# State-space stage of an eight-layer network: a head's cosines and sines spread by products in opposite row halves of TensorE, and the per-head work issued in another order

## The chip, the core and the metric

The kernel runs on one core of a Trainium2 chip. Its engines are TensorE (PE: matrix products, with PEld its weight loads), VectorE (DVE), ScalarE (ACT), GpSimd (POOL) and SyncE (SP, which issues most transfers). Each engine works through a queue of its own in program order, and semaphores hold an instruction until what it needs is there. The metric is device time of the whole kernel in microseconds (us), smaller is better.

## What is computed

The kernel is a network of four layers, each an attention-like block and a feed-forward block. Only the attention-like block of the last layer, a state-space block over 8 sequences ("batches" below) of 512 positions, is touched. The reference, cut to it:

```python
theta = jnp.cumsum(angles[:, :, None, :] * dt[..., None], axis=1)
Bn = _rmsnorm(Bg, B_norm_w); Cn = _rmsnorm(Cg, C_norm_w)
K = _rope(Bn[:, :, None, :] + B_bias, theta)      # x1*cos - x2*sin, x1*sin + x2*cos, rest unchanged
Q = _rope(Cn[:, :, None, :] + C_bias, theta)
...
decay = jnp.exp(ell[:, :, :, None, :] - ell[:, :, None, :, :])   # masked to be causal
S1 = jnp.einsum('bcihn,bcjhn->bcijh', Qc, Kc) * g1c[...] * decay
S2 = jnp.einsum('bcihn,bcjhn->bcijh', Qc, Kpc) * g2c[...] * decay
y_intra = einsum(S1, xc) + einsum(S2, xpc)
...
y = y + D[None, None, :, None] * x
y = y * jax.nn.silu(z)
return y.reshape(b, L, D_INNER) @ W_out
```

Four heads; the angle `theta` differs by head (32 angles each, 4 x 32 = 128 rows), and K and Q of a head are 128 rows, of which the first 64 are turned.

## The kernel before, in words

`ssm_phase` is the last stage of the program. It writes one instruction list per engine by hand (`sp`, `pe`, `act`, `g`, `v`), with a loop over the batches `i` in each and the heads `h` inside. There is no planner: the order of the lines is the order of the queue, and `wait_ge` on named semaphores ties the queues together. All tiles hold float32, 128 partitions by 512 positions unless said. TensorE's results stand in `ps`, eight banks of 512 columns.

For one batch: TensorE projects the angles (`angles`, bank 7), the two gates (`first_gate`, `second_gate`, bank 7), keys and queries (`keys_and_queries`, banks 3 and 4), the means of their squares (`means`) and a row-swapped copy of keys and queries (`turned` on `pe`, banks 0 and 1). VectorE multiplies the angles by the step and sums them along the sequence (`add_angles`), brings them to within one turn by five small operations (`one_turn`); ScalarE takes Sin and, by way of Abs, the cosine of them (tile `th`: row set 0 the angle, 1 the cosine less one, 2 the sine). ScalarE turns the means into reciprocal roots (Ln, then Exp, each behind a load of its table), VectorE applies them (`normed`, `turned_normed`).

Then per head `h`: `spread(h)` on TensorE copies the head's 32 cosines and sines to the 64 turned rows by two products with 0/1 matrices (banks 3 and 4); ScalarE adds the bias (`biased(h)`, tile `tb`); VectorE forms the two addends of K and Q (`prepare(h)`, semaphore `t2`); POOL adds them (`turned(i, h)` on `g`, tile `kq`); TensorE forms Q K (`products(h)`, four products of 512, 384, 256 and 128 columns). ScalarE makes the decays (`dec`, seven Exp per head), POOL weighs their diagonal blocks (`weighed(i, h)`, four operations of 128 columns), VectorE multiplies the products by them (`weigh(h)`), and TensorE sums over the values (`outputs((0, 1))`, `outputs((2, 3))`, two heads at a time in opposite column halves). At the end of a batch VectorE multiplies by the gate (`y`, semaphore `yz`), TensorE projects the values of the next batch (four products into banks 5 and 6, semaphore `pj2`), ScalarE copies them to `xt`, TensorE applies W_out (`out`), VectorE gates once more (`finish`) and adds to the running sum (`add`).

POOL also prepares, ahead of a batch, `low` (`fallen`, four operations of 512 columns) and `mm` (`steps`, eight of 512 columns). A product of float32 stands as two passes in the trace, so `spread(h)` is four PE rows and `products(h)` eight.

Of the kernel before, what the change touches and what calls it, by code (L numbers as in the profile page):

```python
# [12 lines left out]
ALU = mybir.AluOpType  # L13
ACT = mybir.ActivationFunctionType
AX = mybir.AxisListType

B, T, C = 8, 512, 128
# [3369 lines left out]
def ssm_phase(nc, K, out_to):  # L3387
# [3 lines left out]
    H = 4  # L3391
# [3 lines left out]
    with Stage(nc, K, at_once=True) as ctx:  # L3395
# [12 lines left out]
        y = sb("y", 2, T)  # L3408
# [26 lines left out]
        def _(pe):  # L3435
# [21 lines left out]
            def angles(i):  # L3457
                if i >= 2:
                    pe.wait_ge(S["s"], i - 1)
                if i:  # L3460
                    pe.wait_ge(S["z1sb"], i)
                project(i, 7, W("in")[:, 768:896]).then_inc(S["ang"], 1)

            def first_gate(i):
                pe.wait_ge(S["at"], i + 1)
                project(i, 7, W("in")[:, 0:128]).then_inc(S["z0"], 1)
# [5 lines left out]
            def out(i):  # L3472

                pe.wait_ge(S["yz"], i + 1)
                pe.wait_ge(S["z1sb"], min(i + 2, B))
                for n in range(2):
                    last = pe.matmul(ps[:, 7, :], W("out")[:, n * C:(n + 1) * C], y[:, n, :],
                                     start=(n == 0), stop=(n == 1))
                last.then_inc(S["sps"], 1)

            def turn(i):
                def spread(h):

                    if h:
                        pe.wait_ge(HD["t2"][h - 1], i + 1)
                    for n in range(2):
                        last = pe.matmul(ps[:, 3 + n, :], cst(("spread", "spread_sin")[n])[:, h * 128:(h + 1) * 128],  # L3487
                                         th[:, 1 + n, :],
                                         start=True, stop=True)
                    last.then_inc(HD["cps"][h], 1)  # L3490

                pe.wait_ge(S["yz"], i)
                for j in range(NB):
# [3 lines left out]
                last.then_inc(S["pj2"], 1)  # L3497
                pe.wait_ge(S["norm"], i + 1)
                pe.wait_ge(S["cosm"], i + 1)
                pe.wait_ge(S["sin"], i + 1)  # L3500
                spread(0)
                if i:
# [3 lines left out]
                for n in range(2):  # L3506
                    pe.matmul(ps[:, 5 + n, :], dx[:, n * 128:(n + 1) * 128], XN[:, i * T:(i + 1) * T],  # L3507
                              start=True, stop=False, skip_group_check=True)
                if i + 1 < B:
                    angles(i + 1)  # L3510

# [31 lines left out]
                if i + 1 < B:  # L3543
                    first_gate(i + 1)
                    keys_and_queries(i + 1)
                    second_gate(i + 1)
                    means(i + 1)
                outputs((2, 3))
                if i + 1 < B:
# [6 lines left out]
            second_gate(0)  # L3556
            means(0)
            turned(0)
            for i in range(B):
# [4 lines left out]
        def _(act):  # L3564
# [7 lines left out]
            def gates_and_roots(i):  # L3572
                block_gate(i)
                gate(i, 0)
                act.wait_ge(S["clamp"], i + 1)
                act.activation(th[:, 2, :], th[:, 0, :], ACT.Sin).then_inc(S["sin"], 1)
                act.activation(th[:, 1, :], th[:, 0, :], ACT.Abs).then_inc(S["abs"], 1)
# [11 lines left out]
            def turn(i):  # L3589
# [16 lines left out]
                for h in range(H):  # L3606
                    if h + 1 < H:
                        biased(h + 1)

                    act.wait_ge(HD["ell"][h], 16 * (i + 1))  # L3610
                    act.wait_ge(HD["low"][h], i + 1)
                    act.wait_ge(HD["y"][h], i)
                    for jk in range(NB):
# [4 lines left out]
                        if n > 128:  # L3618
                            act.activation(dec[:, h, at + 128:at + n], ellb[:, h, (jk + 1) * 128:T], ACT.Exp,  # L3619
                                           bias=fall)  # L3620
                    last.then_inc(HD["dec"][h], 1)
                if i + 1 < B:
                    gates_and_roots(i + 1)
# [6 lines left out]
        def _(g):  # L3630
# [35 lines left out]
            for i in range(B):  # L3666

                for h in range(H):
                    fallen(i, h)
                for h in range(H):  # L3670
                    steps(i, h)
                for h in range(H):
                    turned(i, h)
                    weighed(i, h)

        @block.vector
        def _(v):
# [51 lines left out]
            def turned_normed(i):  # L3729
# [5 lines left out]
                last.then_inc(S["rot"], 1)  # L3735

            add_angles(0)
            one_turn(0)
            cosines(0)
            for i in range(B):  # L3740
                normed(i)
                turned_normed(i)
# [35 lines left out]
                if i:  # L3778
                    finish(i - 1)
                prepare(1)  # L3780
                if i + 1 < B:
                    add_angles(i + 1)
                weigh(0)
# [7 lines left out]
                if i + 1 < B:  # L3791
                    cosines(i + 1)
                if i:
                    add(i - 1)
                v.wait_ge(HD["y"][H - 1], i + 1)
                v.wait_ge(S["sps"], i)
                v.wait_ge(S["z1sb"], i + 1)
                v.tensor_tensor(y[:], ps[:, 5:7, :], zs[:, i % 2], ALU.mult).then_inc(S["yz"], 1)
            finish(B - 1)
# [146 lines left out]
def const_parts():  # L3946

    i = np.arange(128)
# [19 lines left out]
                                  .astype(np.float32) for h in range(4)], 1),  # L3968
        "spread_sin": np.concatenate([((i[:, None] // 32 == h) & (i[None] < 64) & (i[:, None] % 32 == i[None] % 32))
                                      * np.where(i[None] < 32, -1, 1).astype(np.float32) for h in range(4)], 1),  # L3970
# [147 lines left out]
```

## Time and profile before

| | us |
|---|---|
| median of 3 runs (lowest, highest) | 2903.36 (2899.83, 2909.72) |
| the profiled execution's own time | 2905.23 |
| span of its trace | 2903.4 |
| the state-space stage in it, 2574.2 to 2903.4 | 329.2 |
| one batch of the stage (2747.02 to 2785.02) | 38.0 |

Sums below are made against the profiled execution's 2905.23 us, of which 1.8 us lie outside the span of its trace. Times in rows count from the start of the span; an engine's idle time before a row, with what ended it, stands in square brackets.

### The profile page before, as it was taken

Reading aid. Unit: us, or ns where it says so; the run is one execution under the profiler, and the core shown is the slowest. Engines: PE = TensorE matmul, PEld = TensorE weight load, DVE = VectorE, ACT = ScalarE, POOL = GpSimd, SP = SyncE. Lnnn points to the kernel's source line nnn. Section 1 sums busy time; section 2 is a strip of 40 time slices with the busy share of each in tenths; the row PEclk is TensorE's granted clock in tenths of the full one; section 3 lists DMA queues with packets and bytes.
Section 4 is the critical chain, followed back from the end, with each engine's and each line's share of the span. In section 5 each row is a group of like instructions: output and inputs, shape, how many; then the busy total and the mean of one; then the engine's idle time right before and its main releaser. Section 6 shows DMA issues by size and latency. Waiting matters only on the chain. (4 is left out here: it accounts for less than half of the span.)

```text
span 2903.4 us, 36830 instructions
## 1 busy us (share of the span) xinstructions
PE 2344.3 (81%) x10377; PEld 1041.5 (36%) x10472; DVE 2151.8 (74%) x5906; ACT 1684.0 (58%) x3069; POOL 1036.0 (36%) x1019
## 2 busy tenths in 40 slices
PE   6665378786778989779999989877878888859998
PEld 2211267663343434333333333323331111224443
DVE  6999589995685665566666656678479999667887
ACT  4455344443655656562222268755579999766665
POOL 1332489993244545330000034300030000038886
PEclk8787566777889999989999999999889999979999
DMA  3112675625165655342111123200031111011110
GB/s 133 58 58 73 147 130 104 110 40 147 65 216 108 135 117 110 76 160 63 34 34 38 31 61 101 71 0 0 0 120 44 46 40 45 22 31 37 40 44 26
DMA packets 297801, 211.70 MB, mean 73 GB/s; under 512 B 157640, under 2 KB 262008, under 8 KB 296952
## 3 DMA queue, kind: packets, MB, share of 16 engines
q1 hardware_dynamic: 258992, 189.78, 24.5%
q0 software_dynamic: 20352, 17.05, 4.1%
q10 hardware_dynamic: 18256, 2.52, 0.5%
q8 instruction: 85, 1.39, 0.2%
q14 instruction: 116, 0.95, 0.1%
HBM read 136.24 MB, written 62.52 MB: 68 GB/s over the span
## 5 line engine op out<-in xcount | busy, mean ns | idle before, releaser
L3190 ACT ACTIVATE ca_pw<-ca_ps,ca_mx 128x512 f32<-128x512 f32 x512 | 342.5, 939 | 7.3 <-DVE ca_mx L3226 7.3
L3226 DVE TENSOR_REDUCE ca_mx<-ca_ps 128x1 f32<-128x512 f32 x512 | 311.0, 673 | 0.7 <-PE ca_ps L3157 0.7
L3023 DVE CUSTOM_DVE_ANT_0 mx_sums<-mx_ps,w_w2f 128x384 f32<-128x384 f32 (+3 forms) x512 | 218.0, 486 | 112.7 <-PE mx_ps L2978 111.2
L2966 PE MATMUL gm_ps<-gm_h,w_w2f 128*128 128x512 f32 x512 | 239.0, 607 | 3.1 <-DVE gm_h L3051 3.1
L3190 ACT ACTIVATION_READ_ACCUMULATOR ca_pw<-ca_ps,ca_mx 128x1 f32 x512 | 235.5, 460 | 0.0
L3157 PE MATMUL ca_ps<-qs,ks 128*128 128x512 bf16 x484 | 172.4, 396 | 60.3 <-ACT ca_pw L3190 41.1
L2665 ACT ACTIVATE ta_pw<-ta_ps,w_cst 128x1280 f32<-128x1280 f32 x128 | 167.9, 1321 | 46.1 <-PE ta_ps L2545 32.8
L3095 ACT ACTIVATE gm_h<-gm_ps,w_w2f 128x512 f32<-128x512 f32 x64 | 44.0, 687 | 218.4 <-PE gm_ps L2966 218.4
L2391 ACT ACTIVATE at_pw<-at_ps 128x1280 f32<-128x1280 f32 x128 | 157.1, 1237 | 19.3 <-PE at_ps L2358 19.3
L2797 DVE TENSOR_TENSOR ta_pw<-ta_pw,w_cst 128x384 f32<-128x384 f32 x128 | 70.6, 552 | 131.2 <-ACT ta_pw L2665 102.5
L2710 POOL DMA_INDIRECT Acc<-XN,f_idx x64 | 105.0, 1641 | 162.0 <-DVE XN L2768 147.4
L3167 PE MATMUL ca_o<-ca_pw,ca_vs 128*32 128x512 f32 x1024 | 138.1, 615 | 2.5 <-POOL ca_vs L3201 2.5
L2405 POOL MEMSET at_qs<- 128x1024 uint32 x4 | 3.7, 952 | 379.2 <-POOLq L2875 379.2
L3201 POOL TENSOR_TENSOR ca_vs<-VA,ca_rz 128x64 f32<-128x64 f32 x64 | 18.9, 296 | 329.0 <-DVE ca_rz L3213 329.0
L3157 PEld LDWEIGHTS ca_ps<-qs,ks 128*128 128x128 bf16 x512 | 40.1, 96 | 259.8 <-ACT ca_pw L3190 225.2
L742 DVE TENSOR_REDUCE rs_st<-rs_run 128x32 f32<-128x128 f32 x512 | 122.0, 283 | 14.0 <-ACT XN L767 11.2
L2966 PEld LDWEIGHTS gm_ps<-gm_h,w_w2f 128*128 128x128 f32 x512 | 91.3, 189 | 106.8 <-issue 101.5
L2422 DVE TENSOR_TENSOR at_pw<-at_pw,w_cb_f 128x384 f32<-128x384 f32 x128 | 69.1, 546 | 60.6 <-ACT at_pw L2391 60.6
L640 PE MATMUL ex_hps<-ex_xgt,ex_w 128*128 128x128 f32 x384 | 68.2, 332 | 47.6 <-ACT ex_xgt L790 21.3
L725 DVE TENSOR_TENSOR rs_run<-rs_st,rs_lay 128x96 f32<-128x96 f32 x512 | 105.4, 247 | 0.1
L2414 POOL TENSOR_SCALAR_AFFINE_SELECT at_pw<-at_pw 128x128 f32<-128x128 f32 x128 | 72.5, 567 | 88.1 <-ACT at_pw L2391 86.8
L3638 POOL TENSOR_TENSOR ss_kq<-ss_t 128x512 f32<-128x512 f32 x64 | 85.7, 1360 | 31.6 <-DVE ss_t L3756 31.6
(572 smaller groups left out, 6158.3 us busy)
## 6 DMA issues: line engine op xcount, KB each, us to landing
Pd<-s_p SPq DMA_DIRECT2D x48, 384.0 KB, 4.6
ex_w<-e_w SPq DMA_DIRECT2D x48, 256.0 KB
Qd<-rp_q SPq DMA_DIRECT2D x4, 2048.0 KB
ss_ellb<-Rd SPq DMA_DIRECT2D x32, 256.0 KB, 3.3
qs<-Pd SPq DMA_DIRECT2D x32, 192.0 KB, 4.0
ks<-Pd SPq DMA_DIRECT2D x32, 192.0 KB, 4.4
Pd<-cs_p SPq DMA_DIRECT2D x16, 384.0 KB, 2.4
GX<-Qd SPq DMA_DIRECT2D x44, 128.0 KB
```

The source lines that it names most:

```text
L725: v.tensor_tensor(rows(n, 0, 3, half)[:, :, :, :, 0], state(n - 1, half).unsqueeze(1).to_broadcast([128, 3, V4, N]), given(n, KK, 3), ALU. ...
L742: v.tensor_reduce(state(n, half).rearrange("p v k -> p (v k)"), rows(n, 2, 2, half).rearrange("p r v k s -> p (v k) r s"), AX.XY, ALU.add) ...
L2391: act.activation(pw[:, s % BUF, 0:SPAN], ps[:, s % 2, 0:SPAN], ACT.Exp, scale=float(1 / np.sqrt(D))).then_inc(S["power"], 1)
L2665: act.activation(pw[:, s % BUF, 0:SPAN], ps[:, s % 2, 0:SPAN], ACT.Square, scale=0.25 * 0.5 ** 0.5, bias=cst("rhalf")).then_inc(S["power"], 1)
L2710: g.indirect_dma_start(Acc, bass.IndirectOffsetOnAxis(ap=idx[:, u // 2, at:at + 1], axis=0), y[:, u % 2, c, :], None, compute_op=ALU.add). ...
L2966: last = pe.matmul(at, W(("h1", "h2")[layer])[:, j * 512 + f * 128:j * 512 + (f + 1) * 128], (h0, h1)[layer][:, j, :], start=(j == 0), sto ...
L3023: return v.tensor_tensor_reduce(out=sums[:, bank, at:at + n], in0=ps[:, bank, at:at + n], in1=K["w2f"]("down")[:, T - n:T], scale=-1.0, sc ...
L3157: pe.matmul(ps[:, q % BANKS, :], ks[:, G % 2, h % GH, jk * 128:(jk + 1) * 128], qs[:, G % 2, h % GH, :], start=True, stop=True).then_inc(S ...
L3167: last = pe.matmul(O[32 * a:32 * a + M, G % 2, :], vs[:, h % BUF, jk, :], pw[:, h % BUF, jk, :], start=(jk == 0), stop=(jk == NB - 1), ski ...
L3190: act.activation(pw[:, h % BUF, jk, :], ps[:, (h * NB + jk) % BANKS, :], ACT.Exp, bias=mx[:, h % H, jk:jk + 1], accum_out=z[:, h % H, jk:j ...
L3226: v.tensor_reduce(mx[:, h % H, jk:jk + 1], ps[:, q % BANKS, :], AX.X, ALU.max, negate=True).then_inc(S["top"], 1)
L3638: last = g.tensor_tensor(kq[:, h % 2, K_ if n == 0 else Q_, :], t2[:, h % 2, n, :], t3[:, h % 2, n, :], ALU.add)
```

## The change

It does several things in the one stage. (1) `spread(h)` uses only the 64 rows that hold the head's angles, the cosines' product in one half of the rows and the sines' in the other; for that ScalarE writes the sines shifted by 64 rows, in two instructions of 64 rows where there was one of 128. (2) On TensorE `spread(0)` goes ahead of the projection of the values, and the angles are projected two batches ahead, between `means` and `outputs((2, 3))`. (3) On VectorE `add_angles` moves from the middle of a batch to its end (for the batch after next), `normed` goes ahead of the multiplication by the gate (now a function `gated`), and `add` directly behind `finish`. (4) On ScalarE the decays of head `h` go ahead of `biased(h + 1)`. (5) On POOL `weighed(2)` goes ahead of `turned(2)`. The waits that this needs move with it.

```diff
             def angles(i):
-                if i >= 2:
-                    pe.wait_ge(S["s"], i - 1)
...
             def first_gate(i):
+                if i:
+                    pe.wait_ge(S["s"], i - 1)
                 pe.wait_ge(S["at"], i + 1)
...
             def out(i):
 
                 pe.wait_ge(S["yz"], i + 1)
-                pe.wait_ge(S["z1sb"], min(i + 2, B))
+                pe.wait_ge(S["at"], min(i + 3, B))
...
                     for n in range(2):
-                        last = pe.matmul(ps[:, 3 + n, :], cst(("spread", "spread_sin")[n])[:, h * 128:(h + 1) * 128],
-                                         th[:, 1 + n, :],
-                                         start=True, stop=True)
+                        half = slice(64 * ((h // 2 + n) % 2), 64 * ((h // 2 + n) % 2) + 64)
+                        last = pe.matmul(ps[:, 3 + n, :], cst(("spread", "spread_sin")[n])[half, h * 128:(h + 1) * 128],
+                                         th[half, 1 + n, :], start=True, stop=True)
                     last.then_inc(HD["cps"][h], 1)
 
+                pe.wait_ge(S["norm"], i + 1)
+                pe.wait_ge(S["cosm"], i + 1)
+                pe.wait_ge(S["sin"], i + 1)
+                spread(0)
                 pe.wait_ge(S["yz"], i)
...
-                pe.wait_ge(S["norm"], i + 1)
-                pe.wait_ge(S["cosm"], i + 1)
-                pe.wait_ge(S["sin"], i + 1)
-                spread(0)
...
-                if i + 1 < B:
-                    angles(i + 1)
...
                     means(i + 1)
+                if i + 2 < B:
+                    angles(i + 2)
                 outputs((2, 3))
...
                 act.wait_ge(S["clamp"], i + 1)
-                act.activation(th[:, 2, :], th[:, 0, :], ACT.Sin).then_inc(S["sin"], 1)
+                act.activation(th[64:128, 2, :], th[0:64, 0, :], ACT.Sin)
+                act.activation(th[0:64, 2, :], th[64:128, 0, :], ACT.Sin).then_inc(S["sin"], 1)
...
                 for h in range(H):
-                    if h + 1 < H:
-                        biased(h + 1)
-
...
                     last.then_inc(HD["dec"][h], 1)
+                    if h + 1 < H:
+                        biased(h + 1)
...
-                for h in range(H):
-                    turned(i, h)
-                    weighed(i, h)
+                turned(i, 0)
+                weighed(i, 0)
+                turned(i, 1)
+                weighed(i, 1)
+                weighed(i, 2)
+                turned(i, 2)
+                turned(i, 3)
+                weighed(i, 3)
...
+            add_angles(1)
+            normed(0)
             for i in range(B):
-                normed(i)
                 turned_normed(i)
...
                 if i:
                     finish(i - 1)
+                    add(i - 1)
                 prepare(1)
-                if i + 1 < B:
-                    add_angles(i + 1)
...
-                if i:
-                    add(i - 1)
-                v.wait_ge(HD["y"][H - 1], i + 1)
-                v.wait_ge(S["sps"], i)
-                v.wait_ge(S["z1sb"], i + 1)
-                v.tensor_tensor(y[:], ps[:, 5:7, :], zs[:, i % 2], ALU.mult).then_inc(S["yz"], 1)
+                if i + 2 < B:
+                    add_angles(i + 2)
+                if i + 1 < B:
+                    normed(i + 1)
+                gated(i)
```

The end of a batch on VectorE, before: the last row of `weigh(3)`, the cosine less one (`ss_th`), `add` (`X`), `y`, `normed` (`ss_bc`), `turned_normed` (`ss_rot`), the first of `prepare(0)` (`ss_t`).

```order
L3768 TENSOR_TENSOR ss_dec<-ss_ps,ss_dec 128x128
L3719 TENSOR_SCALAR ss_th<-ss_th 128x512
L3715 TENSOR_TENSOR X<-X,SX 128x512
L3798 TENSOR_TENSOR ss_y<-ss_ps,ss_zs 128x1024
L3725 SCALAR_TENSOR_TENSOR ss_bc<-ss_ps,w_w3a,ss_sq 128x512 x2
L3733 SCALAR_TENSOR_TENSOR ss_rot<-ss_ps,w_w3a,ss_sq 128x512 x2
L3754 SCALAR_TENSOR_TENSOR ss_t<-ss_ps,ss_tb 128x512
```

And in the changed kernel:

```order
L3781 TENSOR_TENSOR ss_dec<-ss_ps,ss_dec 128x128
L3725 TENSOR_SCALAR ss_th<-ss_th 128x512
L3690 TENSOR_TENSOR ss_th<-ss_ps,ss_dtb 128x512
L3692 SCALAR_TENSOR_TENSOR ss_th<-w_cst,ss_th 128x512
L3731 SCALAR_TENSOR_TENSOR ss_bc<-ss_ps,w_w3a,ss_sq 128x512 x2
L3747 TENSOR_TENSOR ss_y<-ss_ps,ss_zs 128x1024
L3739 SCALAR_TENSOR_TENSOR ss_rot<-ss_ps,w_w3a,ss_sq 128x512 x2
L3767 SCALAR_TENSOR_TENSOR ss_t<-ss_ps,ss_tb 128x512
```

`add` is gone from this place, `add_angles` (the two rows on `ss_th` behind the cosine) has come to it, and `normed` stands ahead of `y`.

ScalarE around the start of a batch's heads, before: `biased(0)` (`ss_tb`), the copy to `ss_xt`, `biased(1)`, then the decays of head 0 (`ss_dec`).

```order
L3595 ACTIVATE ss_tb<-ss_bc,w_w3a 128x512 x2
L3603 ACTIVATE ss_xt<-ss_ps 128x1024
L3595 ACTIVATE ss_tb<-ss_bc,w_w3a 128x512 x2
L3617 ACTIVATE ss_dec<-ss_low,COL 128x128
L3619 ACTIVATE ss_dec<-ss_ellb,COL 128x384
```

And in the changed kernel, to the first decay of head 1:

```order
L3597 ACTIVATE ss_tb<-ss_bc,w_w3a 128x512 x2
L3605 ACTIVATE ss_xt<-ss_ps 128x1024
L3616 ACTIVATE ss_dec<-ss_low,COL 128x128
L3618 ACTIVATE ss_dec<-ss_ellb,COL 128x384
L3616 ACTIVATE ss_dec<-ss_low,COL 128x128
L3618 ACTIVATE ss_dec<-ss_ellb,COL 128x256
L3616 ACTIVATE ss_dec<-ss_low,COL 128x128
L3618 ACTIVATE ss_dec<-ss_ellb,COL 128x128
L3616 ACTIVATE ss_dec<-ss_low,COL 128x128
L3597 ACTIVATE ss_tb<-ss_bc,w_w3a 128x512 x2
L3616 ACTIVATE ss_dec<-ss_low,COL 128x128
```

The seven decays of head 0 stand between the copy to `ss_xt` and `biased(1)`.

POOL over the heads of one batch, before: `turned` is the row on `ss_kq`, `weighed` that on `ss_dec`; the row that follows is `fallen` of the next batch.

```order
L3638 TENSOR_TENSOR ss_kq<-ss_t 128x512 x2
L3663 TENSOR_TENSOR ss_dec<-ss_dec,ss_mm 128x128 x4
L3638 TENSOR_TENSOR ss_kq<-ss_t 128x512 x2
L3663 TENSOR_TENSOR ss_dec<-ss_dec,ss_mm 128x128 x4
L3638 TENSOR_TENSOR ss_kq<-ss_t 128x512 x2
L3663 TENSOR_TENSOR ss_dec<-ss_dec,ss_mm 128x128 x4
L3638 TENSOR_TENSOR ss_kq<-ss_t 128x512 x2
L3663 TENSOR_TENSOR ss_dec<-ss_dec,ss_mm 128x128 x4
L3645 TENSOR_TENSOR ss_low<-ss_ellb,w_cst 128x512 x4
```

And in the changed kernel, where neighbours of one kind print as one row:

```order
L3639 TENSOR_TENSOR ss_kq<-ss_t 128x512 x2
L3664 TENSOR_TENSOR ss_dec<-ss_dec,ss_mm 128x128 x4
L3639 TENSOR_TENSOR ss_kq<-ss_t 128x512 x2
L3664 TENSOR_TENSOR ss_dec<-ss_dec,ss_mm 128x128 x8
L3639 TENSOR_TENSOR ss_kq<-ss_t 128x512 x4
L3664 TENSOR_TENSOR ss_dec<-ss_dec,ss_mm 128x128 x4
L3646 TENSOR_TENSOR ss_low<-ss_ellb,w_cst 128x512 x4
```

The `x8` are `weighed(1)` and `weighed(2)`, the second `x4` on `ss_kq` is `turned(2)` and `turned(3)`: head 2's weighing has gone ahead of its turning.

## Rows read from the trace of the kernel before

**Rows 1.** Busy time of each engine in one batch, by window.
```profile
2747.02:2785.02 38.00, 34.76 (x115) 16.80 (x116) 31.03 (x59) 26.11 (x50) 31.92 (x37) 1.00 0.15 42
```
**Rows 2.** Timeline of DVE: start, us, engine, line, operation, idle before.
```profile
2747.02 1.23 DVE L3798 TENSOR_TENSOR ss_y<-ss_ps,ss_zs 128x1024 f32<-128x1024 f32 x1 [0.56 <-PE ss_ps L3530]
...
2752.41 0.69 DVE L3754 SCALAR_TENSOR_TENSOR ss_t<-ss_ps,ss_tb 128x512 f32<-128x512 f32 x1 [1.21 <-PE ss_ps L3487]
...
2761.81 0.29 DVE L3768 TENSOR_TENSOR ss_dec<-ss_ps,ss_dec 128x128 f32<-128x128 f32 x1 [0.15 <-PE ss_ps L3518]
...
2763.79 0.68 DVE L3754 SCALAR_TENSOR_TENSOR ss_t<-ss_ps,ss_tb 128x512 f32<-128x512 f32 x1
...
2774.04 0.67 DVE L3692 TENSOR_SCALAR ss_th<-ss_th 128x512 f32<-128x512 f32 x1
...
2777.06 0.56 DVE L3703 TENSOR_SCALAR ss_th<-ss_th 128x512 f32<-128x512 f32 x1
...
2785.02 1.23 DVE L3798 TENSOR_TENSOR ss_y<-ss_ps,ss_zs 128x1024 f32<-128x1024 f32 x1 [0.56 <-PE ss_ps L3530]
```
**Rows 3.** Timeline of PE over the same batch.
```profile
2744.57 2.37 PE L3530 MATMUL ss_ps<-ss_dec,ss_xt 128*64 128x512 f32 x16
2746.88 1.98 PE L3437 MATMUL ss_ps<-XN,w_w3a 128*128 128x512 f32 x4
2748.70 1.89 PE L3494 MATMUL ss_ps<-w_w3a,XN 128*128 128x256 f32 x8
2750.42 1.88 PE L3487 MATMUL ss_ps<-ss_th,w_cst 128*128 128x512 f32 x4
...
2769.02 2.42 PE L3518 MATMUL ss_ps<-ss_kq 128*128 128x512 f32 x8 [0.60 <-POOL ss_kq L3638]
...
2774.48 2.42 PE L3518 MATMUL ss_ps<-ss_kq 128*128 128x512 f32 x8 [0.74 <-POOL ss_kq L3638]
```
**Rows 4.** Timeline of ACT over the same batch.
```profile
2751.15 1.00 ACT L3603 ACTIVATE ss_xt<-ss_ps 128x1024 f32<-128x1024 f32 x1
2755.04 1.33 ACT L3595 ACTIVATE ss_tb<-ss_bc,w_w3a 128x512 f32<-128x512 f32 x2 [2.89 <-DVE ss_t L3756]
...
2758.35 0.39 ACT L3617 ACTIVATE ss_dec<-ss_low,COL 128x128 f32<-128x128 f32 x1
...
2778.30 0.62 ACT L3576 ACTIVATE ss_th<-ss_th 128x512 f32<-128x512 f32 x1
...
2779.52 1.02 ACT L3580 ACTIVATE ss_sq<-ss_ps 128x1024 f32<-128x1024 f32 x1
...
2785.38 1.06 ACT L3587 ACTIVATE ss_sq<-ss_sq 128x1024 f32<-128x1024 f32 x1
```
**Rows 5.** Timeline of POOL over the same batch.
```profile
2763.92 1.70 POOL L3663 TENSOR_TENSOR ss_dec<-ss_dec,ss_mm 128x128 f32<-128x128 f32 x4
2766.46 2.51 POOL L3638 TENSOR_TENSOR ss_kq<-ss_t 128x512 f32<-128x512 f32 x2 [0.84 <-DVE ss_t L3756]
...
2774.38 2.96 POOL L3663 TENSOR_TENSOR ss_dec<-ss_dec,ss_mm 128x128 f32<-128x128 f32 x4
```
**Rows 6.** Third operation of `one_turn`, all batches (ns min/median/max), and POOL in batch 0.
```profile
L3697 DVE SCALAR_TENSOR_TENSOR ss_th<-ss_th x8: 824/827/1465, 2581.2 to 2851.3; 128x512 f32<-128x512 f32 x8
...
2579.62 5.51 POOL L3645 TENSOR_TENSOR ss_low<-ss_ellb,w_cst 128x512 f32<-128x512 f32 x4 [74.07 <-DMA ss_ellb<-Rd]
```
**Rows 7.** PE in batch 0 and in the last, and a window with its granted clock.
```profile
2600.76 2.87 PE L3487 MATMUL ss_ps<-ss_th,w_cst 128*128 128x512 f32 x4 [2.76 <-DVE ss_t L3756]
...
2892.26 2.38 PE L3530 MATMUL ss_ps<-ss_dec,ss_xt 128*64 128x512 f32 x16 [2.24 <-DVE ss_dec L3768]
...
2601.80:2605.00 3.20, 3.20 (x5) 1.27 (x4) 1.33 (x3) 2.64 (x8) 1.90 (x3) 0.50 0.00 0
```
**Rows 8.** Batch 0: `normed` on DVE and `products(3)` on PE.
```profile
2594.56 1.41 DVE L3725 SCALAR_TENSOR_TENSOR ss_bc<-ss_ps,w_w3a,ss_sq 128x512 f32<-128x512 f32 x2 [4.70 <-ACT ss_sq L3587]
...
2622.50 2.42 PE L3518 MATMUL ss_ps<-ss_kq 128*128 128x512 f32 x8 [0.72 <-POOL ss_kq L3638]
```

More of the change, by code:

```diff
@@ L3557, in _ @@
             means(0)
+            angles(1)
             turned(0)
@@ L3735, in turned_normed, with gated @@
                 last.then_inc(S["rot"], 1)
+            def gated(i):
+                v.wait_ge(HD["y"][H - 1], i + 1)
+                v.wait_ge(S["sps"], i)
+                v.wait_ge(S["z1sb"], i + 1)
+                v.tensor_tensor(y[:], ps[:, 5:7, :], zs[:, i % 2], ALU.mult).then_inc(S["yz"], 1)
             add_angles(0)
@@ L3968, in const_parts @@
                                   .astype(np.float32) for h in range(4)], 1),
-        "spread_sin": np.concatenate([((i[:, None] // 32 == h) & (i[None] < 64) & (i[:, None] % 32 == i[None] % 32))
+        "spread_sin": np.concatenate([(((i[:, None] + 64) % 128 // 32 == h) & (i[None] < 64) & (i[:, None] % 32 == i[None] % 32))
                                       * np.where(i[None] < 32, -1, 1).astype(np.float32) for h in range(4)], 1),
```

## The prediction, made before the changed kernel was run

> **What bounds the kernel now.** Only the state-space stage changes, so I read first the busy time by window over one of its batches [rows 1]: of 38.0 us PE is busy 34.8, POOL 31.9, DVE 31.0, ACT 26.1. No engine is full; a shorter product shortens the batch only where somebody waits for it. The period is the distance of one row and the same row a batch later on DVE: `y` starts at 2747.02 and 2785.02 [rows 2], 38.0 us. Then the timelines of the four engines over this batch [rows 2 to 5], read by the bracket behind each row. DVE waits 1.21 us for `spread(0)` ahead of `prepare(0)` (2752.41) and 0.56 for `outputs((2, 3))` ahead of `y`; PE waits 0.60 and 0.74 for POOL's additions ahead of `products(2)` (2769.02) and `products(3)` (2774.48); ACT waits 2.89 for `prepare(0)` ahead of `biased(1)`. So a batch is one ring through all four engines, and its length is the longest path from an instruction to itself a batch later. I lay that path out for the new order.
>
> **The change, part by part.** *The spread.* Two products follow each other in 1.72 us of PE time (four passes; eight half-long ones start at 2748.70 and the next work at 2750.42 [rows 3]). Nothing in this trace runs in row halves. The nearest row is `outputs`, in column halves: 5120 columns of passes one after the other would take 4.3 us at 0.43 per 512, and the next work starts 2.31 us behind (2744.57 to 2746.88), so its pairs do run side by side. What is over half of 4.3 is 0.16, and the work behind it takes 1.82 to its successor instead of 1.72, so going in and out of halves costs about 0.3. A spread would then take 0.86 + 0.3 = 1.2, the lower bound; the upper is 1.72 + 0.3, should the halves run one after the other. I take 1.2, as the paired rows are the nearest. The Trainium skill, TensorEngine Tiling (Array Packing), Theoretical Speedup, gives up to twice the speed for a dimension of 64; by that a spread is 0.86 and the sum below stays, since `spread(0)` then only ends earlier ahead of `gated`. Its Key Properties say that a change of the tiling mode drains TensorE; the 0.3 of the column halves agrees, and speaks against counting on 0.86.
>
> *The second Sin.* An ACTIVATE of 512 columns on 128 partitions holds ACT 0.51 us (next start at its end less 0.1; 0.62 in its row at 2778.30 [rows 4]). For 64 partitions I have no row with the same length; the bounds are 0 and 0.51 more, and I take 0.51, since two instructions of 512 columns stand where one did. Before, `sq` at 2779.52 stood 0.2 behind what ACT alone would allow (2778.30 + 2 x 0.51), so from Sin to Exp's end (2786.44) it is 8.14 before and 8.14 - 0.2 + 0.51 = 8.45 after.
>
> *POOL's order.* With `weighed(2)` (1.66 to its successor; 1.70 in the row) ahead of `turned(2)` (2.46; row 2.51) [rows 5], `turned(3)` no longer queues behind a weighing: it starts when `prepare(3)` is done. But `products(2)` now lies behind two weighings.
>
> *ACT's order.* `biased(1)` now waits until the seven decays of head 0 are through (2.37 us: from `biased(1)`'s end, 2755.04 + 1.33, to 2758.74 [rows 4]), and these lie behind the copy to `xt`, which needs the value projection, which needs `y`, which now follows `normed`. Before, `biased(1)` waited only for `prepare(0)`.
>
> *DVE's order.* `add_angles` (about 2.0 us) leaves the gap between `prepare(1)` and `weigh(0)`, where everybody waited for it, and goes to the batch's end, where DVE waits for Exp anyway. If that cover went, it would cost its 2.0. `add` goes into the wait ahead of `prepare(1)`.
>
> *What comes late next.* Counted from `products(1)`, `turned(3)` is through after 2.45 + 1.98 + 2.62 + 2.5 = 9.55 us (to `weigh(1)`, it, `prepare(3)`, `turned(3)`; durations as in the ring below), and `one_turn` starts after 3.32 + 2.5 + 4.43 = 10.25. So `weighed(3)` starts 0.7 ahead of `one_turn`, where it started 0.34 behind it (2774.38 and 2774.04 [rows 2, 5]), and POOL goes on to `fallen`, of 512-column operations, while DVE is still in `one_turn`. In the batch shown `one_turn` ran beside `weighed(3)`, of 128-column operations, which stretched to 2.96 [rows 5]; `one_turn` took 3.58 us (2774.04 to 2777.62) [rows 2]. In batch 0 it ran beside `fallen` (2579.62 to 2585.13), and its third operation took 1465 ns against 827 [rows 6], 0.64 more. I count two of its five operations beside `fallen`: 3.58 + 2 x 0.64 = 4.9, less about 0.1 for a shorter start: 4.8. Bounds: 3.6 and 3.58 + 4 x 0.64 = 6.1. Sin waits for `one_turn`; before there was 0.6 to spare.
>
> *The ring after the change*, from the start of `products(2)`, in us: to `weigh(2)` 2.45 (row 2.42 [rows 3] and a handover); `weigh(2)` 1.98 (2761.81 to 2763.79 [rows 2]); `one_turn` 4.8; handover and Sin to Exp's end 8.48; handover and `normed` 1.35 (row 1.41, less 0.09 of overlap [rows 8]); `gated` 1.23 [rows 2]; value projection with its handover and the way out of halves 2.07 (row 1.89 [rows 3]); `xt` 0.95 (row 1.00); decays of head 0 2.37; `biased(1)` 1.38 (row 1.33 [rows 4]); `prepare(1)` 2.62 (2752.41 to ACT's start at 2755.04); `turned(1)` 2.5; `weighed(1)` and `weighed(2)` 3.32; `turned(2)` 2.5 with handover [rows 5]. Sum 38.0 us, as before. The spread's saving lies on no link of it: `spread(0)` (1.2) ends about when `gated` does (1.23), `spread(1)` runs while `biased(1)` still lies behind `xt` and the decays, and spreads 2 and 3 run while DVE is in `weigh(0)` and `weigh(1)` (2.0 each).
>
> *Batch 0* has no `gated`, `finish` or `add` between `normed` and the heads. Before, from `normed` (2594.56) to `products(3)` (2622.50) it took 27.9 us [rows 8]. After: `normed` 1.4, `spread(0)` 1.1, value projection 2.0, then from `xt` along the ring 0.95 + 2.37 + 1.38 + 2.62 + 2.5 + 3.32 + 2.5 to `products(2)` = 15.6, and `products(2)` and `outputs((0, 1))` 4.7 (2769.02 to 2774.48 less the wait of 0.74 [rows 3]): 24.8. With the second Sin ahead of it (0.5) it gains 2.6.
>
> **Sum**: 7 x (38.0 - 38.0) - 2.6 = -2.6 us on 2905.23, 2902.6; I say 2902. The median of the runs shown lies 1.9 below the profiled execution, so against it the same gain is 2900.8.
>
> **Rivals.** *POOL does not get in the way of `one_turn`* (`fallen` comes late, or the two alternate in DVE's favour). Then the gate decides when Sin starts (3.8 behind `products(3)`, 2774.48 to 2778.30, [rows 3, 4], itself 4.7 behind `products(2)`: 8.5 against 9.2) and the ring is 0.75 shorter: -2.6 - 7 x 0.75 = -7.9, 2897. For it: the rows of DVE beside 128-column work. Against: batch 0.
>
> *The halves run one after the other*: the change does not do what it says. `spread(0)` then ends 0.6 behind `gated`, in each batch: -2.6 + 8 x 0.6 = +2.2, 2907. For it: no row of row halves; against: the column halves.
>
> *The granted clock falls in the new gaps of PE* (ends slower). With `products(2)` behind two weighings, PE stands still from the end of `spread(3)` (2.35 + 1.2 behind the start of `products(1)`) to `products(2)` (3.32 + 2.5 behind it), about 2.3 us, in every batch, where it waited 0.60 there. In batch 0 a gap of 2.76 us was followed by a stretch at 0.50 of full clock (1.2 of 2.4 GHz) [rows 7]; in the last batch a gap of 2.24 was not (`outputs` at 2892.26 took its usual 2.38). The new gap lies between. A fall doubles `products(2)`, which is on the ring: up to 2.1 us each. One in every second batch gives -2.6 + 4 x 2.1 = +5.8, 2911; from six on the kernel is slower by over 8.7; eight give +14, 2919.
>
> **How the numbers follow.** 0.3% (8.7 us) is about what a measurement of this kernel can tell from no change. The forecast as worked out: 0.45, with its own range 2896 to 2908 (each link of the ring to 0.1, `one_turn` 0.6 either way in seven batches). POOL out of the way: 0.2, of which most of a half, with any other link a little shorter, crosses 0.3%. Halves in sequence: 0.1. Clock falls: 0.25, half of that beyond 0.3%. Faster 0.17, within 0.68, slower 0.15. The range that leaves out about 2 in 10: 2894 to 2914.
>
> **What would show it.** Spread pairs whose four passes start within 0.5 us of each other and take 0.9 to 1.1; the period of `y` at 38.0 +- 0.4; in `one_turn` two operations near 1.2 to 1.5 us; Sin following `one_turn` and not the gate; `biased(1)` behind decays; `products(2)` waiting some 2.3 us for POOL. I am wrong if the period is below 37.2 (a link I counted lies elsewhere), or if the clock in the stage's windows falls below 1.00 in most batches.

## The result: slower, and the profile after

The changed kernel took 2922.15 us (median of 5 runs, 2918.77 to 2924.88), the kernel before 2905.8 (5 runs, 2899.83 to 2910.2): ratio 1.0055, 95% interval 1.0042 to 1.0067. The forecast was 2902, with 2894 to 2914 as its range. The profiled execution spans 2921.1 us, 17.7 more than before's 2903.4.

First the timeline of PE, the instrument on which the batches can be laid out: products on `ss_kq` are `products`, L3488 is a spread, L3449 `means`. Dots mark rows that are left out.

```profile
2617.21 2.42 PE L3516 MATMUL ss_ps<-ss_kq 128*128 128x512 f32 x8 [2.30 <-POOL ss_kq L3639]
...
2621.88 2.42 PE L3516 MATMUL ss_ps<-ss_kq 128*128 128x512 f32 x8
...
2655.51 3.49 PE L3516 MATMUL ss_ps<-ss_kq 128*128 128x512 f32 x8 [2.29 <-POOL ss_kq L3639]
...
2661.81 2.42 PE L3516 MATMUL ss_ps<-ss_kq 128*128 128x512 f32 x8
...
2670.76 3.45 PE L3449 MATMUL ss_ps<-ss_sq,w_cst 128*128 128x512 f32 x4 [3.10 <-ACT ss_sq L3582]
...
2698.16 3.86 PE L3516 MATMUL ss_ps<-ss_kq 128*128 128x512 f32 x8 [2.30 <-POOL ss_kq L3639]
...
2704.26 2.41 PE L3516 MATMUL ss_ps<-ss_kq 128*128 128x512 f32 x8
...
2713.39 2.43 PE L3449 MATMUL ss_ps<-ss_sq,w_cst 128*128 128x512 f32 x4 [3.28 <-ACT ss_sq L3582]
...
2735.07 4.12 PE L3516 MATMUL ss_ps<-ss_kq 128*128 128x512 f32 x8 [1.45 <-POOL ss_kq L3639]
...
2746.44 2.42 PE L3516 MATMUL ss_ps<-ss_kq 128*128 128x512 f32 x8 [0.30 <-POOL ss_kq L3639]
...
2760.61 1.13 PE L3488 MATMUL ss_ps<-ss_th,w_cst 64*128 64x512 f32 x4 [0.21 <-DVE ss_bc L3731]
2761.74 1.99 PE L3498 MATMUL ss_ps<-w_w3a,XN 128*128 128x256 f32 x8
...
2776.10 1.13 PE L3488 MATMUL ss_ps<-ss_th,w_cst 64*128 64x512 f32 x4
2779.52 4.12 PE L3516 MATMUL ss_ps<-ss_kq 128*128 128x512 f32 x8 [2.29 <-POOL ss_kq L3639]
...
2785.88 2.41 PE L3516 MATMUL ss_ps<-ss_kq 128*128 128x512 f32 x8
...
2820.93 3.91 PE L3516 MATMUL ss_ps<-ss_kq 128*128 128x512 f32 x8 [2.29 <-POOL ss_kq L3639]
...
2827.09 2.41 PE L3516 MATMUL ss_ps<-ss_kq 128*128 128x512 f32 x8
...
2862.34 2.42 PE L3516 MATMUL ss_ps<-ss_kq 128*128 128x512 f32 x8 [2.29 <-POOL ss_kq L3639]
...
2867.01 2.41 PE L3516 MATMUL ss_ps<-ss_kq 128*128 128x512 f32 x8
...
2905.34 2.41 PE L3516 MATMUL ss_ps<-ss_kq 128*128 128x512 f32 x8
```

The rows at 2621.88, 2661.81, 2704.26, 2746.44, 2785.88, 2827.09, 2867.01 and 2905.34 are `products(3)` of the eight batches. Their distances are 39.93, 42.45, 42.18, 39.44, 41.21, 39.92 and 38.33 us, where before had 38.0 six times and 37.13 for the last [rows 3, 8] (its last `products(3)` starts at 2887.59). One batch of after, the last, comes within 0.33 us of the ring of the prediction (38.0); the others take 1 to 4 us more than that one. The rows ahead of `products(3)` show where: `products(2)` is 2.42 us long in a quiet batch, as in [rows 3], and 3.5 to 4.1 in four batches, each time behind an idle 2.29 to 2.30. What that is, the windows tell (columns: length, busy time of PE, its weight load, DVE, ACT, POOL with instruction counts, then granted clock, DMA share, GB/s):

```profile
2776.90:2779.50 2.60, 0.33 (x2) 0.00 (x0) 2.60 (x9) 2.59 (x8) 2.57 (x3) 1.00 0.13 33
2779.50:2782.90 3.40, 3.38 (x5) 1.74 (x6) 1.28 (x3) 1.91 (x2) 2.04 (x2) 0.51 0.46 151
...
2670.20:2673.70 3.50, 2.94 (x4) 1.41 (x5) 0.43 (x1) 2.80 (x4) 3.42 (x4) 0.52 0.00 0
...
2735.00:2738.50 3.50, 3.43 (x5) 1.73 (x6) 1.92 (x4) 2.72 (x8) 3.50 (x10) 0.53 0.21 59
```

Around the gap of batch 4, the first two lines, PE does 0.33 us of work in 2.6 at full granted clock; when it starts again, the clock is at half (1.2 of 2.4 GHz). It need not fall just then: in batch 1 the window from 2655.50 to 2656.60, the start of the product, is still at 1.00, the one from 2656.60 to 2660.10 at 0.52, and `outputs` behind the product is slow as well (2.95 us instead of 2.37). After has seven such stretches between 2640 and 2900: at `products(2)` of batches 1, 2, 4 and 5, at `products(1)` of batch 3 (2735.07), and at the `means` that start at 2670.76 and 2713.39, behind waits of 3.10 and 3.28. Before has none there.

Now DVE: `normed` of batch 0, then the end of a batch with a fall, and last `one_turn` ahead of the last batch:

```profile
2596.91 1.39 DVE L3731 SCALAR_TENSOR_TENSOR ss_bc<-ss_ps,w_w3a,ss_sq 128x512 f32<-128x512 f32 x2
...
2783.68 0.29 DVE L3781 TENSOR_TENSOR ss_dec<-ss_ps,ss_dec 128x128 f32<-128x128 f32 x1 [2.90 <-PE ss_ps L3516]
...
2785.65 0.69 DVE L3698 TENSOR_SCALAR ss_th<-ss_th 128x512 f32<-128x512 f32 x1
2786.37 1.20 DVE L3701 TENSOR_SCALAR ss_th<-ss_th 128x512 f32<-128x512 f32 x1
2787.61 1.47 DVE L3703 SCALAR_TENSOR_TENSOR ss_th<-ss_th 128x512 f32<-128x512 f32 x1
2789.11 1.46 DVE L3706 SCALAR_TENSOR_TENSOR ss_th<-ss_th 128x512 f32<-128x512 f32 x1
2790.60 1.15 DVE L3709 TENSOR_SCALAR ss_th<-ss_th 128x512 f32<-128x512 f32 x1
...
2867.93 0.83 DVE L3703 SCALAR_TENSOR_TENSOR ss_th<-ss_th 128x512 f32<-128x512 f32 x1
2868.79 1.46 DVE L3706 SCALAR_TENSOR_TENSOR ss_th<-ss_th 128x512 f32<-128x512 f32 x1
```

The late `products(2)` lets `weigh(2)` wait 2.90 us, and `one_turn` starts behind it, by now wholly beside POOL's `fallen`: 6.1 us (2785.65 to 2791.75), against 4.7 for that of the last batch, where only the last two operations meet `fallen`, and 3.58 before [rows 2]. POOL and ACT at the same place (ACT's last row is `biased(1)`, straight behind the decays):

```profile
2784.96 5.06 POOL L3646 TENSOR_TENSOR ss_low<-ss_ellb,w_cst 128x512 f32<-128x512 f32 x4
```
```profile
2791.79 0.63 ACT L3577 ACTIVATE ss_th<-ss_th 64x512 f32<-64x512 f32 x1 [2.00 <-DVE ss_th L3709]
2792.43 0.63 ACT L3578 ACTIVATE ss_th<-ss_th 64x512 f32<-64x512 f32 x1
2793.08 0.63 ACT L3579 ACTIVATE ss_th<-ss_th 128x512 f32<-128x512 f32 x1
...
2808.46 1.32 ACT L3597 ACTIVATE ss_tb<-ss_bc,w_w3a 128x512 f32<-128x512 f32 x2
```

So Sin is late as well, `means` waits 3.04 to 3.28 us on PE, and in two of four such batches the clock fell there once more.

**The 17.7 us added up.** On the clock of each trace batch 0 brings `products(3)` 0.6 earlier (2621.88 against 2622.50 [rows 8]). The seven periods without falls would be 7 x 38.33 = 268.3, against 265.1 before (2887.59 - 2622.50): +3.2. What the periods have above 38.33 is 1.60 + 4.12 + 3.85 + 1.11 + 2.88 + 1.59 + 0 = 15.15. From the last `products(3)` to the end both take 15.8. Together -0.6 + 3.2 + 15.15 = 17.7.

### The profile page after: what moved, and what is told of

It is laid out like the page before. It is cut to its first block and busy times, and to the rows that moved or that the text cites. A ratio compares the mean times of both kernels' runs of the same rounds, so it can differ in the third digit from the quotient of the medians.

```text
span 2921.1 us, 36934 instructions
## 1 busy us (share of the span) xinstructions
PE 2353.7 (81%) x10472; PEld 1032.4 (35%) x10472; DVE 2160.1 (74%) x5906; ACT 1690.2 (58%) x3077; POOL 1032.4 (35%) x1019
## 5 line engine op out<-in xcount | busy, mean ns | idle before, releaser
L3157 PE MATMUL ca_ps<-qs,ks 128*128 128x512 bf16 x512 | 181.2, 397 | 52.4 <-ACT ca_pw L3190 34.8
L3516 PE MATMUL ss_ps<-ss_kq 128*128 128x512 f32 (+3 forms) x256 | 84.6, 477 | 29.2 <-POOL ss_kq L3639 28.0
```

The lines of the kernel that those rows point to most:

```text
L3157: pe.matmul(ps[:, q % BANKS, :], ks[:, G % 2, h % GH, jk * 128:(jk + 1) * 128], qs[:, G % 2, h % GH, :], start=True, stop=True).then_inc(S ...
L3516: last = pe.matmul(ps[:, at // T, at % T:at % T + n], kq[:, h % 2, K_, jk * 128:(jk + 1) * 128], kq[:, h % 2, Q_, jk * 128:T], start=True, ...
```

## Experiments

The theory after the result (Theory 1): POOL's new order holds `turned(2)` back, PE stands still ahead of `products(2)`, the clock falls, and the doubled products push `one_turn` beside `fallen`. Against it: the ring is longer without any fall (Theory 2), or the row halves themselves are slow (Theory 3). Each kernel's time stands beside runs of the kernel before on the same chip; "period" is the distance of `products(3)` from batch to batch in its trace.

**POOL's old order in the changed kernel.**

```diff
-                weighed(i, 2)
                 turned(i, 2)
+                weighed(i, 2)
                 turned(i, 3)
```


> The changed kernel with POOL's old order of the heads: head 2 is turned ahead of being weighed, all else as changed. Theory 1 (PE's gap ahead of products(2), about 2.3 us, lets the granted clock fall; the fall doubles products(2) and pushes one_turn beside fallen): the gap shrinks by the 1.7 us of one weighing, the clock stays at 1.00 in nearly all batches, and the ring is also shorter by up to 1.5 us; period of products(3) 36.5 to 37.5 us against 40.5, time 2893 to 2900. Theory 2 (the cost is the second Sin, the decays ahead of biased(1) and one_turn beside POOL's long operations, whatever the clock does): about 39.5, 2914. Theory 3 (row halves themselves are slow): unchanged, 2922.

Measured: 2899.48 us (before 2907.78), ratio 0.9966, 0.9953 to 0.9979; period 36.98 in six of seven (37.00 in the last). Timeline of PE, `products(2)` and `products(3)`:

```profile
2765.85 2.40 PE L3516 MATMUL ss_ps<-ss_kq 128*128 128x512 f32 x8 [1.18 <-POOL ss_kq L3639]
...
2770.86 2.42 PE L3516 MATMUL ss_ps<-ss_kq 128*128 128x512 f32 x8 [0.30 <-POOL ss_kq L3639]
```

The gap is 1.18, the product 2.40, and `one_turn` is back at 3.74. No product of the heads runs at half clock. One fall is left, behind the last batch's wait for `weigh(3)` ahead of `outputs((2, 3))`:

```profile
2886.48 3.86 PE L3528 MATMUL ss_ps<-ss_dec,ss_xt 128*64 128x512 f32 x16 [2.24 <-DVE ss_dec L3781]
```

It lies behind the last `products(3)` and is in no period. Two swapped lines turn the loss into a gain.

**Two idle products in the gap.** Their result is read by nobody; the output stays.

```diff
                 spread(3)
+                if i:
+                    pe.wait_ge(S["s"], i)
+                for _ in range(2):
+                    project(i, 7, W("in")[:, 0:128])
                 products(2)
```


> The changed kernel with two more products of 512 columns on PE between spread(3) and products(2), into the bank of the gate, where the next gate overwrites them: work whose result nobody reads, 1.7 us that fits into the gap of 2.3. Theory 1: the clock stays up, products(2) takes 2.4 us instead of up to 4.1, the period comes to the 38.3 of the one batch without a fall, time 2906 to 2910. Theory 2: as the changed kernel, 2920 to 2924. Theory 3: as the changed kernel.

Measured: 2909.19 us (before 2907.78), ratio 1.0004, 0.9993 to 1.0015; period 38.32 to 38.37 in six of seven (37.78 in the first), `products(2)` 2.42 and `one_turn` 4.7 in these. Timeline of PE, `products(1)` of batch 0 and `products(2)` of batch 4:

```profile
2615.88 4.11 PE L3516 MATMUL ss_ps<-ss_kq 128*128 128x512 f32 x8 [1.45 <-POOL ss_kq L3643]
...
2775.50 2.42 PE L3516 MATMUL ss_ps<-ss_kq 128*128 128x512 f32 x8 [0.37 <-POOL ss_kq L3643]
```

No `products(2)` runs at half clock. Two falls are left elsewhere: at `products(1)` of batch 0, the first row, behind 1.45 us and a wait of 2.19 one row earlier, and at the last `outputs((2, 3))`, as in the run before. PE does more work than in the change and the kernel is faster (ratio 1.0004 against 1.0055): the idle time, not the work, was the loss. This also gives the ring without falls in six batches instead of one: 38.34 against 38.0 before, so Theory 2 is worth 0.34 us a batch.

**Row halves alone in the kernel before.** The halves and the two Sins, old orders (the 0/1 matrix of the sines, not shown, is shifted with them).

```diff
-                        last = pe.matmul(ps[:, 3 + n, :], cst(("spread", "spread_sin")[n])[:, h * 128:(h + 1) * 128],
-                                         th[:, 1 + n, :],
-                                         start=True, stop=True)
+                        half = slice(64 * ((h // 2 + n) % 2), 64 * ((h // 2 + n) % 2) + 64)
+                        last = pe.matmul(ps[:, 3 + n, :], cst(("spread", "spread_sin")[n])[half, h * 128:(h + 1) * 128],
+                                         th[half, 1 + n, :], start=True, stop=True)
...
-                act.activation(th[:, 2, :], th[:, 0, :], ACT.Sin).then_inc(S["sin"], 1)
+                act.activation(th[64:128, 2, :], th[0:64, 0, :], ACT.Sin)
+                act.activation(th[0:64, 2, :], th[64:128, 0, :], ACT.Sin).then_inc(S["sin"], 1)
```


> The kernel before with the row halves and the two Sin instructions alone, no order changed. Theories 1 and 2: spread(0) and spread(1) were waited for there, and each pair takes 0.6 us less; the second Sin takes back up to 0.5; clock stays up; period 37.2 to 37.8, time 2897 to 2903. Theory 3: slower than before, 2908 or more.

Measured: 2907.76 us (before 2907.78), ratio 1.0000, 0.9989 to 1.0012; period 37.9 in five of seven, 36.96 for the last, one at 38.98. The halves are not slow, so Theory 3 falls; but the gain I expected of them did not come. `means` starts 6.9 us behind `products(3)`, where it was 6.2 before: the second Sin takes back what `spread(0)` gives. The pass time that the other spreads gave up is idle time of PE ahead of `products(1)` and `products(2)` now, and once the clock fell behind it (timeline of PE, `products(1)` of batch 3 and `products(2)` of batch 4):

```profile
2730.72 4.12 PE L3518 MATMUL ss_ps<-ss_kq 128*128 128x512 f32 x8 [1.84 <-POOL ss_kq L3639]
...
2774.56 2.42 PE L3518 MATMUL ss_ps<-ss_kq 128*128 128x512 f32 x8 [1.31 <-POOL ss_kq L3639]
```

**`fallen` held until `one_turn` is done.**

```diff
             for i in range(B):
+                if i:
+                    g.wait_ge(S["clamp"], i + 1)
                 for h in range(H):
                     fallen(i, h)
```


> The changed kernel with POOL waiting for the end of one_turn before it goes on to fallen of the next batch (from batch 1 on). one_turn then takes 3.6 us at most in every batch instead of 3.7 to 6.7. Theory 1: the gap and the falls of the clock stay, only their second half (one_turn pushed beside fallen) goes: 2909 to 2916. Theory 2: nearly all of the loss goes, 2900 to 2906. Theory 3: unchanged.

Measured: 2912.71 us (before 2907.78), ratio 1.0014, 1.0002 to 1.0026; period 37.74 or 37.75 in three batches, 39.2 to 39.4 in the four whose `products(2)` took 3.3 to 4.1. Timeline of PE, DVE and POOL in one of these:

```profile
2805.00 3.89 PE L3516 MATMUL ss_ps<-ss_kq 128*128 128x512 f32 x8 [2.29 <-POOL ss_kq L3639]
...
2812.53 0.69 DVE L3707 SCALAR_TENSOR_TENSOR ss_th<-ss_th 128x512 f32<-128x512 f32 x1
2813.26 0.43 DVE L3710 TENSOR_SCALAR ss_th<-ss_th 128x512 f32<-128x512 f32 x1
...
2813.76 4.23 POOL L3646 TENSOR_TENSOR ss_low<-ss_ellb,w_cst 128x512 f32<-128x512 f32 x4 [3.28 <-DVE ss_th L3710]
```

The gap and the falls at `products(2)` are as in the change, four in seven (batch 0 has one at `products(1)`, behind 1.46); `one_turn` takes 2.8 to 3.2 from batch 2 on. The batch without a fall is 0.6 shorter than the 38.34 of the filler, which prices the prediction's rival of POOL out of the way (0.75). A fall costs 1.5 to 1.7 us here. In the change one at `products(2)` costs about 3.1: batch 5's adds 1.49 to `products(2)` and, a period later, 1.6 to `one_turn` (6.3 against 4.7). Half of the price is the collision behind it.

**POOL's new order alone in the kernel before.**

```diff
-                for h in range(H):
-                    turned(i, h)
-                    weighed(i, h)
+                turned(i, 0)
+                weighed(i, 0)
+                turned(i, 1)
+                weighed(i, 1)
+                weighed(i, 2)
+                turned(i, 2)
+                turned(i, 3)
+                weighed(i, 3)
```


> The kernel before with one part of the change alone: POOL's order with the weighing of head 2 ahead of its turned sums; spread in full rows, one Sin, PE, ACT and DVE in the old order. Theory 1 (POOL's order opens PE's gap ahead of products(2), the link grows by up to 1.4 us a batch as between the run with POOL's old order, 36.98, and the run with the filler, 38.33, and in most batches the granted clock falls in that gap): the gap is 2 us or more, products(2) takes 3.3 to 4.1 us in four or more of seven batches, those batches are 1.3 us or more longer than the others, and the time is 2916 to 2928. Theory 2 (only the longer link): products(2) takes 2.42 in all batches, the period is 38.9 to 39.5, and the time 2911 to 2917. If the order costs only together with the other parts: period 38.0, 2904 to 2909.

Measured: 3000.46 us (before 2907.11), ratio 1.0325, 1.0304 to 1.0347; period 50.8 to 51.2. None of the three expectations held. Timeline of ACT, POOL and PE:

```profile
2760.24 1.33 ACT L3595 ACTIVATE ss_tb<-ss_bc,w_w3a 128x512 f32<-128x512 f32 x2 [2.99 <-DVE ss_t L3761]
...
2764.08 1.69 POOL L3663 TENSOR_TENSOR ss_dec<-ss_dec,ss_mm 128x128 f32<-128x128 f32 x4 [4.63 <-ACT ss_dec L3617]
...
2768.27 4.63 PE L3518 MATMUL ss_ps<-ss_kq 128*128 128x512 f32 x8 [6.03 <-POOL ss_kq L3638]
```

I had forgotten ACT. In its old order `biased(3)` stands ahead of the decays of head 2, and waits for `prepare(2)`; `weighed(2)` waits for those decays and now has `turned(2)` behind it. PE stands still for 6.0 us in every batch, and `products(2)` runs at half clock each time (4.2 to 4.6). So without ACT's new order POOL's is a heavy loss, and this run does not tell what POOL's order does together with it.

**Halves undone, with POOL's old order.** The run with POOL's old order, with the spread in full rows and one Sin (the diff of the halves above, reversed).

> The changed kernel with POOL's old order, and the row halves undone: the spread in full rows (1.7 us instead of 1.1), one Sin, the sines not rotated. What the new orders of PE, ACT and DVE give is then told from what the halves give. If the saved pass time is on the ring only through spread(0) and the value projection (about 0.6 a batch) and the second Sin costs 0.64 on the same ring, the two cancel: period 36.8 to 37.2, 2896 to 2903, and no fall of the clock in the batches. If the halves carry the gain of the run with POOL's old order: period 37.6 to 38.2 and 2903 to 2909. If the second Sin is what costs: period 36.2 to 36.5, 2892 to 2896.

Measured: 2898.14 us (before 2907.11), ratio 0.9969, 0.9958 to 0.9979; period 36.86, no fall in a batch. The first case. The gain over before comes from the new orders of PE, ACT and DVE; the halves add nothing to it (36.98 with, 36.86 without).

**All new orders, only the halves undone.** The same diff, reversed, in the changed kernel itself: POOL's new order stays.

> The changed kernel with all its new orders, POOL's too, and only the row halves undone: spread in full rows, one Sin. Theory 1 (the clock falls because PE stands still for 2.29 us ahead of products(2), and 0.7 of that is the pass time which the halves took out of spread(3)): the gap shrinks to about 1.6 us, as in the runs whose gaps of up to 1.45 were followed by no fall; products(2) takes 2.42 in all or nearly all batches, the period is 38.1 to 38.4, and the time 2904 to 2910. Rival (the order alone brings the falls, whatever the spread takes): products(2) takes 3.3 to 4.1 in four or more of seven batches and the time is 2916 to 2924.

Measured: 2905.7 us (before 2905.28), ratio 0.9997, 0.9987 to 1.0007; period 38.13. Timeline of PE:

```profile
2764.95 2.42 PE L3516 MATMUL ss_ps<-ss_kq 128*128 128x512 f32 x8 [1.63 <-POOL ss_kq L3638]
...
2769.62 2.41 PE L3516 MATMUL ss_ps<-ss_kq 128*128 128x512 f32 x8
```

With the longer `spread(3)` the gap is 1.63 instead of 2.29, and no product of the eight batches runs at half clock. (That gaps of up to 1.45 had no fall behind them, as I wrote, holds for the run with POOL's old order; the change has one such fall, at 2735.07.) It takes both parts to lose: POOL's order makes the gap, the shorter spread widens it. The order costs 1.27 us a batch even so (38.13 against 36.86).

**Decays of head 0 ahead of the copy to `xt`**, on the run with POOL's old order.

```diff
-                act.wait_ge(S["pj2"], i + 1)
-                act.wait_ge(HD["y"][H - 1], i)
-                act.activation(xt[:].rearrange("p j f -> p (j f)"), ps[:, 5:7, :].rearrange("p n t -> p (n t)"),
-                               ACT.Copy).then_inc(S["xt"], 1)
...
                     last.then_inc(HD["dec"][h], 1)
+                    if not h:
+                        act.wait_ge(S["pj2"], i + 1)
+                        act.wait_ge(HD["y"][H - 1], i)
+                        act.activation(xt[:].rearrange("p j f -> p (j f)"), ps[:, 5:7, :].rearrange("p n t -> p (n t)"),
+                                       ACT.Copy).then_inc(S["xt"], 1)
                     if h + 1 < H:
                         biased(h + 1)
```


> The changed kernel with POOL's old order, and on ACT the decays of head 0 ahead of the copy to xt, so that biased(1) waits for xt alone. In the run with POOL's old order the decays stood between xt (end 2789.2 of that trace) and biased(1) (2791.47), and prepare(1) followed biased(1). If biased(1) behind the decays is the link that sets the batch: prepare(1) starts when add ends on DVE, about 0.85 us earlier, the period goes from 36.98 to 36.0 to 36.3, and the time is 2891 to 2896. If another link sets it (POOL's long operations beside one_turn, or the gate): the period stays at 36.8 to 37.0 and the time at 2897 to 2903.

Measured: 2893.36 us (before 2907.11), ratio 0.9958, 0.9944 to 0.9972; period 36.60 to 36.62: the time is in the first case, the period between the two. `biased(1)` no longer waits behind decays, and the next link shows on PE:

```profile
2756.78 2.39 PE L3516 MATMUL ss_ps<-ss_kq 128*128 128x512 f32 x8 [1.18 <-DVE ss_dec L3782]
```

`products(1)` waits for `weigh(0)` on DVE, where it had waited for POOL.

**The same with the halves undone.**

> The run with the decays of head 0 ahead of xt, with the row halves undone (full rows, one Sin). If the halves and the second Sin cancel there as they did between the runs of POOL's old order with and without halves (36.98 and 36.86): period 36.4 to 36.7, 2890 to 2896. If the earlier end of one_turn makes the second Sin the link that sets the batch: period 35.9 to 36.2 and 2886 to 2891. If the shorter spread is the link: period 36.9 to 37.2, 2896 to 2901.

Measured: 2894.61 us (before 2905.28), ratio 0.9954, 0.9937 to 0.9971; period 36.39: the first case, at its edge. These two are the fastest versions of the study, and their times don't tell them apart.

## Why the prediction was wrong

- **Spread, 1.2 us: right.** From `spread(0)` at 2760.61 to the next work at 2761.74 it is 1.13, so the halves do run side by side, and the 0.3 for their in and out was near (0.27 above 0.86).
- **Second Sin, +0.51: too small.** 64 partitions take 0.63 as 128 do, and the three starts are 0.64 and 0.65 apart. From the first Sin to `sq` it is 1.83 (2871.52 to 2873.35 ahead of the last batch), where the sum had 3 x 0.51 = 1.53.
- **`products(2)` behind two weighings, about 2.3 us of idle PE: right** (2.29).
- **`one_turn` 4.8 beside `fallen`: right without a fall** (4.7). Here the Trainium skill, SBUF — State Buffer, "SBUF: two separate sides", says that DVE and GpSimd share a port pair, which a GpSimd operation or a DVE operation with two SBUF inputs or in a two-port mode holds for its whole instruction while the other is blocked. The traces agree: beside `fallen` an operation of 0.43 us (its time with POOL quiet, in the run with `fallen` held) takes 1.15 to 1.20 and one of 0.69 takes 1.46 to 1.47, the same 0.7 to 0.8 more for short and long, as a wait would do and a shared rate would not.
- **Ring 38.0 us a batch: right within 0.33** (38.33, and 38.32 to 38.37 with the filler), of which the way from Sin to `sq` is 0.30. But the base was off: I subtracted 38.0 seven times, and the last period of before is 37.13, so another 0.9 was lost there.
- **Batch 0, -2.6: measured -0.6.** From `normed` (2596.91) to `products(3)` it is 24.97, against 24.8 forecast. What lies ahead of `normed` was mis-sized: it starts 2.35 later than in [rows 8], not 0.5. `one_turn` there ended 1.1 later (0.3 of it because the stage starts later in that trace), the second Sin lengthened the way to `sq` by 0.8, and `means` ran wholly at half clock (3.75 us against 3.35).
- **The step that failed: "The forecast as worked out: 0.45", the case without falls, as the likeliest against 0.25 for "the granted clock falls in the new gaps".** I had put the new gap between one of 2.76 us with a fall and one of 2.24 without [rows 7], which says that either is possible, and then built the sum on the case without. The falls came: behind four of the seven gaps of 2.29 to 2.30. That is the "one in every second batch" of the rival. A fifth came in a place that the prediction did not list: at `products(1)` of batch 3, whose wait had grown from 0.52 to 1.45. The prediction's own sign of being wrong, a clock below 1.00 in most batches, came true in five of the eight, batches 1 to 5.
- **And its price: "up to 2.1 us each"; measured about 3.1** for one at `products(2)`. The product itself grew by 1.1 to 1.7 and not by 2.1, since the half-clock stretch can end within it or, as in batch 1, run on into `outputs`. The rest came from what the prediction had in another paragraph and did not connect: a later `weigh(2)` puts `one_turn` wholly beside `fallen`. And the wait that follows from that ahead of `means` brought two more falls. By the rival's own numbers the time would have been 2911; with 15.15 us for the falls and what follows them, and the two terms above (2.0 for batch 0, 3.2 for the periods), the sum of 2902.6 comes to 2923, against 2922.8 in the profiled execution.

That the gap is the cause is shown by three runs that close it, or narrow it to 1.63, in three ways (POOL's order, the filler, the longer spread) and end the falls at `products(2)` each time. What decides between a fall and none behind the same 2.29 us is not shown: batches 0, 6 and 7 had the gap and no fall. The idle time alone does not decide it, as a wait of 1.45 had a fall behind it while one of 2.29 had none.

## What to carry to other kernels

When a change shortens work on an engine that nobody waits for, look at what the saved time becomes: here 0.7 us of spread became idle TensorE ahead of a product on the ring, and the idle time cost more than the work had. Where two rivals have equal support in the rows, price the bad one through to its end, with what the late instruction then collides with, before calling the good one likeliest. And an order on one queue is only as good as the orders of the queues that feed it: POOL's new order cost some 25 us in the changed kernel (16 us above the kernel before with it, 8 below without it) and 93 where ACT kept its old order.

## What the runs showed of the hardware

- TensorE at half clock behind an idle 2.28 to 2.30 us ahead of `products(2)` four times out of seven in the change, and four out of seven with `fallen` held; behind 2.24 ahead of the last `outputs((2, 3))` in five of the eleven traces; behind 1.79 to 1.91 once in seven (halves alone: 1.84 had a fall, 1.91 none); behind 1.45 or 1.46 in three of 41 (one is batch 3 of the change); behind 1.63 to 1.65 (full rows, new order) in none of eight.
- A ScalarE ACTIVATE on 64 partitions took as long as on 128: 0.63 us for 512 columns. Splitting one by partitions doubles its time.
- One DVE operation of 512 columns, three neighbours: `one_turn`'s multiply-add 0.69 us with POOL quiet, 0.83 beside POOL's 128-column operations, 1.46 beside its 512-column ones.
